# Joints between the stages of an eight-core two-layer "macaron" kernel: order of the first products, tiling of the last expert, and placement of two weight splits

## What was changed

- **Opening.** The first slab of up weights (640 columns of `w0`) is loaded in two parts: 384 columns from ScalarE's DMA queue, the other 256 from SyncE's. ScalarE makes the high part of the first 384 columns ahead of its load of the Gelu table; their low part is made by VectorE between the normalised `x` and `xh`. The other 256 columns follow behind the division of `x`.
- **First products.** In an FFN stage the passes of the first two blocks of columns that use `xh` now stand ahead of the gate product, and the passes that use `xl` behind it.
- **Warm products.** Ahead of a stage's transpositions stand 11 instead of 12 (10 in the first stage, as before), behind them 1 instead of 2.
- **Last expert.** Its down products go by tiles of 128 tokens into two separate PSUM banks, with a signal for each tile; VectorE weighs each tile when it is there, and in `f0a`, `f0b` and `f1a` takes the layer norm's statistics (`bn_stats`) of the tile at once. In `f1b` each tile is stored by its own DMA.
- **Two low parts** of layer 1's up weights are made in steps 0 and 1 of `f1a`, not behind expert 7 of `f0b`.
- **Start of the sum.** The two products with `b2d` come first, then the two with `ident_half`.
- The semaphores of the two attention stages are now shared by name, with counts that go on.

```diff
@@ -86,6 +86,7 @@
 ROUTED0 = 3
+EARLY = 3 * P
 HALVES_AT = 5
...
@@ -196,6 +200,7 @@
         Y1 = (4, 5, TP)
+        Y0_LAST, Y1_LAST = (4, CB), (TP, CB)
...
@@ -235,7 +244,7 @@
             def up0(n):
-                at = slice(0, P + H0) if n == 0 else slice(P + n * SLAB0, P + n * SLAB0 + H0)
+                at = slice(P + n * SLAB0, P + n * SLAB0 + H0)
                 sp.dma_start(raw(n), a["w0"][:, at]).then_inc(sem(f"up0_in{n}"), 16)
...
@@ -271,9 +280,10 @@
                 third1(i)
-            sp.wait_ge(*done("f1b", "x_done", 1))
-            sp.dma_start(out.rearrange("(t p) d -> p t d", p=P), x[:, :, :]).then_inc(sem("out_done"), 16)
-            sp.wait_ge(sem("out_done"), 16)
+            for t in range(T):
+                sp.wait_ge(*done("f1b", "x_done", t + 1))
+                sp.dma_start(out[t * P:(t + 1) * P, :], x[:, t, :]).then_inc(sem("out_done"), 16)
+            sp.wait_ge(sem("out_done"), T * 16)
@@ -335,6 +345,8 @@
         def _(act):
+            act.dma_start(up_raw[:, 0:EARLY], a["w0"][:, 0:EARLY]).then_inc(sem("early_in"), 16)
+
             def high(n):
@@ -373,6 +385,9 @@
                 features(ph)
+                if ph == "f0a":
+                    act.wait_ge(*up_in(0))
+                    act.activation(wh0[:, EARLY:P + H0], up_raw[:, EARLY:P + H0], ACT.Copy).then_inc(sem("high"), 1)
                 for n in highs.get(-1, ()):
@@ -446,8 +461,9 @@
             deviation("f0a", "in")
+            act.wait_ge(sem("early_in"), 16)
+            act.activation(wh0[:, 0:EARLY], up_raw[:, 0:EARLY], ACT.Copy).then_inc(sem("early_high"), 1)
             load_table(ACT.Gelu)
-            high(0)
             ffn0("f0a", {-1: (1,), **{2 * n - 3: (n,) for n in range(2, NE)}, 12: ("attention",)})
@@ -460,9 +476,9 @@
-            def moments(ph, of, src, meanwhile=None):
-
-                for t in range(T):
+            def moments(ph, of, src, meanwhile=None, taken=0):
+
+                for t in range(taken, T):
                     link.also(dve.bn_stats(stats[:, t, :], src(t)))
@@ -485,9 +501,9 @@
-            def normalise(ph):
+            def normalise(ph, taken=0):
                 dve.wait_ge(*whole(ph))
-                moments(ph, "in", lambda t: x[:, t, :])
+                moments(ph, "in", lambda t: x[:, t, :], taken=taken)
                 for t in range(T):
@@ -524,11 +540,15 @@
-            def prep(ph, between=None):
-                normalise(ph)
-                if between:
-                    between()
+            def prep(ph, taken=0):
+                normalise(ph, taken)
+                if ph == "f0a":
+                    dve.wait_ge(sem("early_high"), 1)
+                    dve.tensor_tensor(wl0[:, 0:EARLY], up_raw[:, 0:EARLY], wh0[:, 0:EARLY], ALU.subtract).then_inc(sem("early_low"), 1)
                 split_x(ph)
+                if ph == "f0a":
+                    dve.wait_ge(sem("high"), 1)
+                    dve.tensor_tensor(wl0[:, EARLY:P + H0], up_raw[:, EARLY:P + H0], wh0[:, EARLY:P + H0], ALU.subtract).then_inc(sem("low"), 1)
@@ -541,12 +561,15 @@
                 dve.tensor_copy(acc[:, :, :], ps[:, CB, 0:SEQ].rearrange("p (t d) -> p t d", d=P)).then_inc(signal(ph, "acc_init"), 1)
-                for e in range(NE):
+                def weigh(e, t, bank):
+                    return dve.scalar_tensor_tensor(out=acc[:, t, :], in0=ps[:, bank, t * P:(t + 1) * P], scalar=cw[:, t, e:e + 1],
+                                                    in1=acc[:, t, :], op0=ALU.mult, op1=ALU.add)
+
+                for e in range(NE - 1):
                     dve.wait_ge(*done(ph, "down", 2 * e + 2))
                     for t in range(T):
-                        ins = dve.scalar_tensor_tensor(out=acc[:, t, :], in0=ps[:, Y0[e % 3], t * P:(t + 1) * P], scalar=cw[:, t, e:e + 1],
-                                                       in1=acc[:, t, :], op0=ALU.mult, op1=ALU.add)
+                        ins = weigh(e, t, Y0[e % 3])
                     ins.then_inc(signal(ph, "weighed"), 1)
@@ -555,8 +578,13 @@
-                dve.wait_ge(*done(ph, "weighed", NE))
                 tr = lambda t: acc[:, t, :]
+                dve.wait_ge(*done(ph, "weighed", NE - 1))
+                for t in range(T):
+                    dve.wait_ge(*done(ph, "last_down", t + 1))
+                    ins = weigh(NE - 1, t, Y0_LAST[t])
+                    link(ins)
+                    link.also(dve.bn_stats(stats[:, t, :], tr(t)))
@@ -564,7 +592,7 @@
-                moments(ph, "out", tr, less_mean)
+                moments(ph, "out", tr, less_mean, taken=T)
                 dve.wait_ge(*done(ph, "xb", 1))
@@ -572,17 +600,22 @@
-            def ffn1(ph):
+            def ffn1(ph, lows):
+                lows = dict(lows)
+
+                def weighed(e, t, bank):
+                    return dve.scalar_tensor_tensor(out=x[:, t, :], in0=ps[:, bank, t * P:(t + 1) * P],
+                                                    scalar=cw[:, t, e - 1:e] if e else 0.5, in1=x[:, t, :],
+                                                    op0=ALU.mult, op1=ALU.add)
+
                 def weigh(e):
                     for t in range(T):
-                        ins = dve.scalar_tensor_tensor(out=x[:, t, :], in0=ps[:, Y1[e % 3], t * P:(t + 1) * P],
-                                                       scalar=cw[:, t, e - 1:e] if e else 0.5, in1=x[:, t, :],
-                                                       op0=ALU.mult, op1=ALU.add)
-                    ins.then_inc(signal(ph, "weighed" if e < STEPS1 - 1 else "x_done"), 1)
+                        ins = weighed(e, t, Y1[e % 3])
+                    ins.then_inc(signal(ph, "weighed"), 1)
@@ -595,11 +628,20 @@
                         weigh(e - LAG1)
-                for e in range(STEPS1 - LAG1, STEPS1):
+                    for n in lows.get(e, ()):
+                        low(n)
+                for e in range(STEPS1 - LAG1, STEPS1 - 1):
                     weigh(e)
+                dve.wait_ge(*done(ph, "weighed", STEPS1 - 1))
+                for t in range(T):
+                    dve.wait_ge(*done(ph, "last_down", t + 1))
+                    weighed(STEPS1 - 1, t, Y1_LAST[t]).then_inc(signal(ph, "x_done"), 1)
+                    if ph == "f1a":
+                        dve.wait_ge(*done(ph, "x_done", t + 1))
+                        link.also(dve.bn_stats(stats[:, t, :], x[:, t, :]))
             def attention(ph, layer):
-                prep(ph)
+                prep(ph, taken=T if layer == 1 else 0)
                 if layer == 0:
@@ -692,21 +734,28 @@
             dve.wait_ge(sem("ident"), 1)
-            prep("f0a", lambda: low(0))
+            prep("f0a")
             ffn0("f0a", {e: (e + 3,) for e in range(NE - 3)})
             prep("f0b")
-            ffn0("f0b", {e: (NE + e,) if e < NE - 1 else (LOADS - 2, LOADS - 1) for e in range(NE)})
+            ffn0("f0b", {e: (NE + e,) for e in range(NE - 1)})
             prep("f1a")
-            ffn1("f1a")
+            ffn1("f1a", {0: (LOADS - 2,), 1: (LOADS - 1,)})
             attention("a1", 1)
             prep("f1b")
-            ffn1("f1b")
+            ffn1("f1b", {})
         def _(pe):
+            def on_high(dst, whi, wlo, src_h, start=True):
+                pe.matmul(dst, whi, src_h, start=start, stop=False, skip_group_check=True)
+                pe.matmul(dst, wlo, src_h, start=False, stop=False, skip_group_check=True)
+
+            def on_low(dst, whi, src_l):
+                return pe.matmul(dst, whi, src_l, start=False, stop=True, skip_group_check=True)
+
             def product(dst, whi, wlo, src_h, src_l, start=True, stop=True, before_rest=None):
@@ -727,11 +776,11 @@
             def prep(ph):
-                keep_warm(10 if ph == "f0a" else 12)
+                keep_warm(10 if ph == "f0a" else 11)
                 transposes(lambda t: xn[:, t, :], CB).then_inc(signal(ph, "tp_act"), 1)
-                keep_warm(2)
+                keep_warm(1)
                 pe.wait_ge(*done(ph, "xh", 1))
@@ -753,19 +802,23 @@
                 prep(ph)
+                if first:
+                    pe.wait_ge(sem("early_low"), 1)
+                shared, early = slice(0, P), w_up0(0, 0)
+                on_high(ps[:, Y0[2], 0:SEQ], wh0[:, shared], wl0[:, shared], xh[:, :])
+                on_high(ps[:, 0, half(0)], wh0[:, early], wl0[:, early], xh[:, :])
                 gates(ph, 0)
-                if first:
-                    pe.wait_ge(sem("low"), 1)
-                product(ps[:, Y0[2], 0:SEQ], wh0[:, 0:P], wl0[:, 0:P], xh[:, :], xl[:, :],
-                        before_rest=done(ph, "split", 1)).then_inc(signal(ph, "sh"), 1)
+                pe.wait_ge(*done(ph, "split", 1))
+                on_low(ps[:, Y0[2], 0:SEQ], wh0[:, shared], xl[:, :]).then_inc(signal(ph, "sh"), 1)
+                on_low(ps[:, 0, half(0)], wh0[:, early], xl[:, :])
                     e = k // 2
-                    if first and k % 2 == 0:
```

(74 more changed lines are left out.)

## The computation

```python
x = x + 0.5 * L0_ffn(layernorm(x))      # stage f0a
x = x + L0_attn(layernorm(x))           # stage a0, 16 heads
x = x + 0.5 * L0_ffn(layernorm(x))      # stage f0b
x = x + 0.5 * L1_ffn(layernorm(x))      # stage f1a
x = x + L1_attn(layernorm(x))           # stage a1, causal
x = x + 0.5 * L1_ffn(layernorm(x))      # stage f1b

def L0_ffn(x):                          # 8 experts, 128 -> 512 -> 128, top 2
    out = 0.5 * gelu(x @ shared_W + shared_b)
    for e in range(8):
        out = out + combine[:, e] * (gelu(x @ W1[e] + b1[e]) @ W2[e] + b2[e])
    return layernorm(out) * gamma + beta

def L1_ffn(x):                          # a shared one and 8 experts, 128 -> 256 -> 128, top 2
    return swiglu(x, sw1, sw2, sw3) + sum(w[:, e] * swiglu(x, ew1[e], ew2[e], ew3[e]) for e in range(8))
```

## Baseline

| what | value |
| --- | --- |
| time, median of 3 runs | 202.57 us (202.15 to 204.13) |
| the profiled execution: its own time | 204.02 us |
| the profiled execution: span of its slowest core, core 4 | 201.8 us |
| spans of the seven other cores | 198.2 to 199.0 us |
| mean granted TensorE clock: core 4, the other cores | 0.983; 0.998 to 1.000 |
| core 4, first 15.8 us: granted clock | 0.78 |
| PE, DVE, ACT, POOL busy (core 4) | 93%, 59%, 47%, 10% |
| share of the chain that ended last: PE, DVE, ACT, DMA | 85%, 7%, 2%, 2% |
| of it `keep_warm` products on PE | 13% |

### Profiler output for the unedited kernel

One profiled execution on the slowest core, in us unless ns is written; L12 is line 12 of the kernel. 1 busy time (PEld: TensorE's weight loads), 2 busy tenths in 40 slices (PEclk: granted clock), 3 DMA queues, 4 the chain that ended last, 5 costly groups with the idle time before them and its releaser, 6 DMA issues.

```text
span 201.8 us, 3742 instructions; the slowest of 8 cores (198.2 to 201.8 us)
## 1 busy us (share of the span) xinstructions
PE 188.6 (93%) x1411; PEld 149.1 (74%) x1422; DVE 118.5 (59%) x371; ACT 94.4 (47%) x194; POOL 19.9 (10%) x45
## 2 busy tenths in 40 slices
PE   6699999989999998999999699998999999899994
PEld 2499999936645454899999279997665556589993
DVE  2642342288697687432434974556569768674554
ACT  3664677623425673667676153224531465333220
POOL 2000900400100000022000000000001344000000
PEclk9859999999999999999999999999999999999999
DMA  4999798700000000000000000000000000000000
GB/s 98 207 299 324 230 201 278 238 0 0 3 0 0 0 3 0 2 3 0 0 3 0 0 0 3 2 0 3 2 0 3 0 0 3 0 0 0 3 2 26
DMA packets 6465, 9.77 MB, mean 48 GB/s; under 512 B 928, under 2 KB 2864, under 8 KB 6448
## 3 DMA queue, kind: packets, MB, share of 16 engines
q1 hardware_dynamic: 6448, 9.54, 16.8%
HBM read 9.41 MB, written 0.13 MB: 47 GB/s over the span
## 4 chain that ended last, share of the span: by engine, by line
PE 85%; DVE 7%; ACT 2%; issue 2%; DMA 2%; POOL 0%; DVEq 0%; POOLq 0%; ACTq 0%
PE ps L796 14%; PE ps L720 13%; PE ps L711 9%; PE ps L715 9%; PE ps L712 9%; PE ps L836 8%; PE ps L954 4%; PE ps L929 3%; PE ps L932 2%; PE ps L987 2%; DMA x<-in_x 2%; DVE mx L660 1%; PE ps L888 1%; PE ps L741 1%; PE ps L893 1%
## 5 line engine op out<-in xcount | busy, mean ns | idle before, releaser
L720 PE MATMUL ps<-idle 128*128 128x512 bf16 x159 | 42.2, 393 | 6.7 <-DVE x L571 2.3
L711 PE MATMUL ps<-xh,wh 128*128 128x256 f32 x138 | 43.4, 314 | 0.0
L712 PE MATMUL ps<-xh,wl 128*128 128x256 f32 x138 | 39.8, 289 | 0.0
L715 PE MATMUL ps<-xl,wh 128*128 128x256 f32 x138 | 39.8, 288 | 0.0
L389 ACT ACTIVATE arena<-ps,cols 128x256 f32<-128x256 f32 x64 | 26.6, 468 | 16.7 <-PE ps L715 16.6
L796 PE MATMUL ps<-wd,arena 128*128 128x128 f32 x256 | 33.4, 276 | 0.0
L720 PEld LDWEIGHTS ps<-idle 128*128 128x128 bf16 x170 | 15.6, 100 | 23.4 <-issue 3.6
L796 PEld LDWEIGHTS ps<-wd,arena 128*128 128x128 f32 x256 | 31.4, 194 | 0.1
L712 PEld LDWEIGHTS ps<-xh,wl 128*128 128x128 f32 x138 | 27.3, 198 | 0.0
L711 PEld LDWEIGHTS ps<-xh,wh 128*128 128x128 f32 x138 | 27.3, 198 | 0.0
L715 PEld LDWEIGHTS ps<-xl,wh 128*128 128x128 f32 x138 | 27.2, 197 | 0.0
(11 more groups left out here) (119 smaller groups left out, 224.3 us busy)
## 6 DMA issues: line engine op xcount, KB each, us to landing
up_raw<-in_w SPq DMA_DIRECT2D x3, 768.0 KB, 7.7
wd<-in_w SPq DMA_DIRECT2D x8, 256.0 KB, 7.8
up_raw<-in_w SPq DMA_DIRECT2D x7, 256.0 KB, 7.6
wd<-in_w SPq DMA_DIRECT2D x3, 384.0 KB, 9.5
aw<-in_attention SPq DMA_DIRECT2D x1, 640.0 KB, 11.8
rows<-in_rows SPq DMA_DIRECT2D x1, 384.0 KB, 10.0
up_raw<-in_w SPq DMA_DIRECT2D x1, 320.0 KB, 4.4
rope<-in_rope SPq DMA_DIRECT2D x1, 256.0 KB, 12.1
```

Source lines behind the costliest of these rows:

```text
L711: pe.matmul(dst, whi, src_h, start=start, stop=False)
L712: pe.matmul(dst, wlo, src_h, start=False, stop=False)
L715: return pe.matmul(dst, whi, src_l, start=False, stop=stop)
L720: pe.matmul(ps[:, bank, :], idle[:, 0:P], idle[:, :], start=True, stop=True)
```

## Timing with the edit

The edit saved 1.5% of the run time.

The changed kernel takes 199.46 us (median of 4 runs, 199.17 to 199.59); the kernel before took 202.36 us in the same rounds (201.06 to 204.13). The ratio is 0.9853, with a 95% interval of 0.9816 to 0.989: about 2.9 us less.

The account below looks back on a forecast made before the run. TensorE was taken to bound the middle of every stage, its work unchanged, with savings at the joints and opening. Terms summed to 5.2 us, less 0.5 us taken back, giving 197.9 us, range 196.5 to 199.8 us.

Parts of the forecast that it names:

- in the opening the first product can start about 1.0 us sooner: Opening: low part of 640 columns (0.82 us) held up xh and gates; 384 columns split earlier save about 1.0 us.
- The rival of the prediction: Joints: fewer warm products let the granted clock fall, ending at about 204.9 us; chance 0.03 for slower by over 1%.
- One warm product less is 0.2 us at each of five joints, 1.0 us: Joints: the twelve warm products end after xn's first tile is there; one less saves 0.2 us at each of five.
- The two low parts leave the path, 1.2 us: End of f0b: 1.28 us on VectorE between the last weighing and the statistics leave the path, saving 1.2 us.
- The last expert by tiles, 0.5 us in each L0 stage and 0.4 us in the two L1 stages: Stage ends: first tile's work hides behind the second; 1.0 us in f0a and f0b together, 0.4 in f1a and f1b.
- Passes on xh ahead of the gates, 0.6 us: Joints: filling the wait for xT with passes on xh, and shorter warm-up, saves 0.2 us in three stages.
- I take back 0.5 us: Within a stage: 0.5 us deducted for gates and expert weights coming about 0.5 us later, and for semaphores between finer steps.

## Afterwards

### Why the prediction was right in direction and range, and what it missed

The forecast was 197.9 us with a range of 196.5 to 199.8; the kernel took 199.46 us. The range held it and the direction was right, but the gain was 2.9 us where 4.7 were forecast, counted from 202.57 us. That the time fell into the range is partly luck: the sum had two terms that were too large by 1.2 and 0.7 us, lacked one of 0.8 us and took back 0.5 us that were not lost, and nothing in it stood for TensorE at half speed in the opening, which cost the old kernel some 1.3 us and the new one 2.3.

**The main cause of the measured outcome.** The work at the joints between the stages became shorter by about 4.1 us, most of it from three things: two low parts of weights left VectorE's path (1.15 us), the last expert goes by tiles (1.2 us), and four small products stand in a new order (0.8 us). Against that the opening became dearer, since `x` landed later behind a load on a second queue and TensorE idled before its clock had risen. With 13 warm products (products of a constant tile that keep TensorE busy) in the opening of both kernels instead of 10, so that neither ran at half speed there, they took 201.03 and 197.16 us: 3.9 us. As written, with 10, the new one lost 2.3 us more (199.46), since the passes of four cores started 0.21 instead of 0.12 us apart until up to 13.7 us; and the old one lost 1.3 us in the median of these rounds (202.36). 3.9 + 1.3 - 2.3 is the 2.9 us that was measured; the four times come from different rounds, and those of the kernel before scatter most. (A core without half-speed passes is called undisturbed.)

**The failed step: "in the opening the first product can start about 1.0 us sooner".** The forecast took the low part of 640 columns, 0.82 us between `xn` and `xh`, off the path, and that did happen: from the normalised `x` (`xn`) to the transposition of the experts' weights an undisturbed core went from 5.91 to 5.18 us. But the load that was to bring the early columns went out 0.01 us ahead of `x` on another queue, and `x` landed later: its statistics (the first `bn_stats`) began at 4.20 to 4.80 us, not at 3.07 to 4.05. On an undisturbed core 0.93 us of later `x` ate the 0.73 us: 0.2 us dearer where 1.0 us of gain was forecast. On the four cores with `x` at 4.62 us and later it did more:

| core | statistics of x start, us | TensorE idle ahead of the transpositions, us | last pass at half speed, us | span, us |
| --- | --- | --- | --- | --- |
| 1, 7, 5, 2 | 4.20, 4.21, 4.24, 4.25 | 0.54, 0.43, 1.21, 0.47 | none | 194.3, 194.3, 194.3, 194.5 |
| 6, 3, 0 | 4.62, 4.71, 4.80 | 0.84, 0.93, 1.02 | 13.5, 13.6, 13.7 | 196.8, 196.9, 196.9 |
| 4 | 4.80 | 1.03 | 10.7 | 195.9 |

With the same load issued behind `x` the kernel took 196.28 us, 3.2 us less. The Trainium skill says in "DMA: Bandwidth & Descriptors", section "Queues, rings and completion order", that each DMA engine takes turns between the queues that have work for it, a packet at a time. The traces agree: `x` needed 3.7 us beside the load of the other queue and 2.2 us ahead of it, on the same core.

**The rival of the prediction had the cost, at another place.** It let the clock fall at the joints, by fewer warm products, and came to 204.9 us. There the clock did not fall: on every core that has an entry of the clock the first one, full speed, lasts to within 0.6 us of the end, and behind the opening no core has passes 0.21 us apart. The half speed came in the opening, whose ten warm products were the same as before: on the four slow cores TensorE had run them all at the lower level, idled for 0.84 to 1.03 us, and rose to the upper level only at 11.0 to 14.1 us. Three warm products more took that away with `x` as late as before, 197.16 us.

**"One warm product less is 0.2 us at each of five joints, 1.0 us": 0.3 us.** The warm products ended after the first tile of `xn`, but `xh` (the high part of the transposed `x`) waits for both tiles to be transposed, and the second tile comes 0.3 us behind the first. `xn` to `xh` went from 1.04 to 1.01 us at a0, from 1.11 to 1.02 at f0b, f1a and f1b, and from 1.11 to 1.09 at a1: 0.3 us in all. The wait that ended last was behind the one that the rows were read for.

**"The two low parts leave the path, 1.2 us": 1.15 us.** Putting them back alone lengthened f0b by 1.15 us, and f1a not at all.

**"The last expert by tiles, 0.5 us in each L0 stage and 0.4 us in the two L1 stages": 1.2 us in all for 1.4.** From the weighing of the last expert but one to the statistics or the end of the stage, the changed kernel is shorter by 0.44 us in f0a, 0.38 in f0b, 0.12 in f1a and 0.24 in f1b. That is read from two traces. A wait for both tiles, put into the kernel with the early load behind `x`, cost 2.2 us (198.45 against 196.28), but this kernel keeps the finer waits too and is worse than the old one at that place.

**"Passes on xh ahead of the gates, 0.6 us": 0.7 us.** From `xh` to the transposition of the experts' weights f0b went from 3.78 to 3.54 us; in f1a and f1b what is left of their gain, the other terms taken off, is as much. No run puts the old order back alone, so this term is the least certain.

**"I take back 0.5 us" because the gates come later: not needed.** The transposition came 3.54 us behind `xh` all the same, sooner than before, and only in the opening is a new wait seen there, where TensorE stood 0.38 us for the low part of expert 1.

**A term that was missing: 0.8 us.** The diff also changes the order of the four small products that start the sum (`b2d`, `b2d`, `ident_half`, `ident_half` and no longer in turns), and the forecast gave it nothing. The old order put back, with the early load behind `x` in both kernels, made the two L0 stages longer by 0.39 and 0.40 us.

Together, on an undisturbed core: +0.2 for the opening, -0.8 for the sum's start, -1.2 for the last expert, -1.15 for the low parts, -0.3 for the warm products and -0.7 for the passes is about -4.0 us; its span lost 3.9.

### What to carry to other kernels

A transfer that is issued early on a second queue is not free: ask what it runs beside, and keep it behind the one transfer on which the first work waits. After a change to an opening, look at the distance between passes on every core, not at the mean clock of one. TensorE starts at the lower level, and to let it idle before it has risen is dear: 0.84 to 1.03 us of idle time behind the ten warm products cost up to 2.0 us (spans of 196.9 us, against 194.9 with `x` as late and three warm products more). And where a filler is shortened, follow the wait behind it to its second input before its length is counted as a gain.

### What the runs showed of the hardware

The mean granted clock leaves out the start. A trace has entries of the clock, and the mean counts the stretch before the first of them as full speed. On cores 0, 3, 4 and 6 of the changed kernel the mean is 1.00, while passes of 256 columns start 0.21 us apart from 8.4 to 13.7 us (10.7 on core 4); their first entries, full speed, stand at 13.97, 14.13, 11.04 and 13.97 us, behind the last of these passes. Where TensorE falls after it has risen there is an entry: core 4 of the kernel before has full speed at 5.15 us, half at 8.56 and full at 15.39. By the Trainium skill, "TensorE: Matmul & The Clock Gate", section "Wait — 56ns, not 53.3ns?", back-to-back products of N columns start N / 1.2 GHz apart on the lower level, by which the estimate for 256 columns is 0.213 us; the trace agrees. The same page, "Seeing it yourself", calls the clock's events in traces unreliable; on these cores the entries agree with the distance between the passes.

What separates the cases is the idle time and what TensorE had done before it. The changed kernel and the one with the low parts put back have the same opening; on their sixteen cores it went so between the ten warm products and the transpositions:

| idle time, us | ten warm products took, us | cores | what followed |
| --- | --- | --- | --- |
| 0.37 to 0.54 | 4.31 to 4.43 | 6 | passes at full speed |
| 0.72 to 1.03 | 4.42 to 4.43, all at the lower level | 6 | half speed until 10.98 to 14.13 us |
| 0.92 and 0.99 | 4.34 and 4.31, the last one quicker | 2 | full speed, a fall at 9.2 us, back at 12.6 us |
| 0.78 and 1.21 | 4.05 and 3.67, the last ones quicker | 2 | passes at full speed |

So on these cores an idle time of 0.7 us or more was harmless only where the clock had been up for a while (entries at 5.22 and 4.44 us). Three warm products more fit this: the two cores that still idled for about 0.9 us had entries at 4.59 and 4.55 us. In the kernel before and in the one with the old opening there is a second idle time, ahead of the first products that need `xh`, and one core of eight each fell at 8.56 and 8.47 us, behind idle times of 0.68 and 1.06 us and of 0.52 and 1.28 us; another core of the kernel before idled for 0.93 and 1.07 us and did not fall. Which cores fall there can't be told from these rows.

Two products with 8 rows and two with 128 rows of stationary operand took 1.15 us with the 8-row ones first and 1.55 us in turns, up to the start of the products behind them, 0.40 us for two changes more. The Trainium skill, "TensorEngine Tiling (Array Packing)", section "Key Properties", says that a change of tiling mode drains TensorE. Whether 8 and 128 rows are two such modes no run here shows, nor is it told apart from the dependence of the second product on the first.
